# Forty-five late sorting stages move into the relational layer, the pairs' metadata into the table stage, and the long builds compare against a row of numbers in PSUM

## What was changed

The first 91 stages (k up to 13) stay ahead of layer 0. The 45 stages of k = 14 to 16, with six turns, are spread over the 26 passes of the relational layer's loop, at most two in a pass; their turns use PSUM bank 7. The metadata of the pairs is computed inside the table stage: integer fields before the loop, then limits, masks and the four products at chosen blocks. Both long builds of layer 0 take their row of numbers 0..127 from PSUM bank 7 (float32) instead of SBUF (bf16); layer 2 keeps the SBUF row. The relational layer's bias products share bank 6, and the table stage's products use banks 0 to 3. In layer 2 eleven pairs of a window are zeroed and ten copied by ScalarE, where it was ten and nine.

```diff
-            pair_steps(sort_all())
+            sort_to = sorting()
+            sort_to(EARLY_STAGES)
+            link(V.tensor_copy(bank(7, 0, P), lane[:, :]))
+
+            def numbers(layer):
+                return bank(7, 0, P) if layer == "l0" else iota_bf[:, 0:P]
...
-                    iota_bf[:, 0:P].unsqueeze(1).to_broadcast([P, GS, P]),
+                    numbers(layer).unsqueeze(1).to_broadcast([P, GS, P]),
                     node_loc_bf[:, ds(g * GS, GS)].unsqueeze(2).to_broadcast([P, GS, P]), ALU.is_equal)
...
-                        iota_bf[:, 0:P].unsqueeze(1).to_broadcast([P, GS, P]),
+                        numbers("l0").unsqueeze(1).to_broadcast([P, GS, P]),
                         src_lo[:, ds(g * GS, GS)].unsqueeze(2).to_broadcast([P, GS, P]), ALU.is_equal)
...
# VectorE, the relational layer's loop over b
                         .then_inc(S("rel1_read"), 1)
+                sort_to(stages_by[2 * b])
                 if b:
                     dve.wait_ge(S("rel1_folded"), b)
...
+                sort_to(stages_by[2 * b + 1])
...
# VectorE, the table stage
+            keys = sort_to(len(NETWORK))
+            pair_fields_of(keys)
             for b in range(BLOCKS):
...
+                if b == 0:
+                    pair_limits()
+                elif b < 5:
+                    pair_masks_of(b - 1)
+                elif b == 9:
+                    pair_numbers()
+                elif b == 13:
+                    pair_rows()
+                elif b == 17:
+                    pair_dst_of()
+                elif b == 21:
+                    pair_src_of()
...
# TensorE, the relational layer's loop, then the table stage
+                if b in turn_after:
+                    turn_keys(turn_after[b])
...
+                if b == 7:
+                    pe.wait_ge(S("step_of_tile"), 5)
+                    on_pairs([(j, tile_no_bf[:, a * 4 + j:a * 4 + j + 1].to_broadcast([TROW, P]))
+                              for j in range(4) for a in range(2)])
+                elif b == 11:
...
+                    on_pairs([(j, field(a, j)) for j in range(4) for a in (2, 3)])
+                elif b == 15:
...
+                    on_pairs([(j, field(1, j)) for j in range(4)])
+                elif b == 19:
...
+                    on_pairs([(j, field(0, j)) for j in range(4)])
...
# layer 2: TensorE zeroes, ScalarE copies
-                for a in range(0, CSTEP, 4):
+                for a in range(0, CSTEP + 1, 4):
...
-                    A.activation(window(super_parity(k, 2))[:, ds(at * P + P, (CSTEP - 1) * P)],
-                                 pair_sums(k - 2, 1), ACT.Copy).then_inc(S("pairs_copied"), 1)
+                    A.activation(window(super_parity(k, 2))[:, ds(at * P + P, CSTEP * P)],
+                                 pair_sums(k - 2, 1, CSTEP + 1), ACT.Copy).then_inc(S("pairs_copied"), 1)
```

More of the change, by code:

```diff
@@ L115, in gnn_kernel @@
         assert WINDOW * P + 2 * CSTEP * P <= at[0]
+        OVER = at[0] - 3 * CSTEPS
         w1_sb = carve(2 * NREL * F)
@@ L123, in gnn_kernel @@
         attr_split = work[:, EP // 32:EP // 32 * 5 // 2].bitcast(bf16)
-        pair_masks = work[:, 0:2 * CSTEPS].bitcast(bf16)
-        pair_valid = work[:, 2 * CSTEPS:3 * CSTEPS]
+        pair_masks = arena[:, OVER:OVER + 2 * CSTEPS].bitcast(bf16)
+        pair_valid = arena[:, OVER + 2 * CSTEPS:OVER + 3 * CSTEPS]
         w0_pq_sb = carve(2 * F)
@@ L385, in gnn_kernel, with turn_bank @@
             TURNS += [(before, 1 << k - 10), (before + k - 9, 1 << 8)]
+        NETWORK = [(k, j) for k in range(1, 17) for j in range(k - 1, -1, -1)]
+        EARLY_STAGES = sum(range(1, 14))
+        is_turned = lambda i: NETWORK[i][0] >= 10 and NETWORK[i][1] in (NETWORK[i][0] - 1, 8)
+        EARLY_TURNS = sum(map(is_turned, range(EARLY_STAGES)))
+        stages_by = []
+        turn_after = {0: EARLY_TURNS}
+        done, turned_so_far = EARLY_STAGES, EARLY_TURNS + 1
+        for half in range(2 * (BLOCKS + 1)):
+            if done < len(NETWORK) and not (half % 2 and is_turned(done)):
+                done += 1
+                if done < len(NETWORK) and is_turned(done):
+                    turn_after[half // 2 + 1] = turned_so_far
+                    turned_so_far += 1
+            stages_by.append(done)
+        assert done == len(NETWORK) and turned_so_far == len(TURNS)
+        def turn_bank(n):
+            return n % 2 if n < EARLY_TURNS else 7
         def super_parity(k, lag):
@@ L695, in copy_XT @@
                     act.wait_ge(S("xT_psum"), time * len(XG) + q + 1)
-                    A.activation(XT[0:F, q * 512:q * 512 + nb * P], bank(q % 2, 0, nb * P, F), func)\
+                    A.activation(XT[0:F, q * 512:q * 512 + nb * P], bank(q % 2 + (4 if time == 2 else 0), 0, nb * P, F),
+                                 func)\
                         .then_inc(S("xT"), 1)
@@ L758, in _, with copy_upper @@
                     .then_inc(S("wa"), 1)
-            for n, (swaps, w) in enumerate(TURNS):
+            def copy_upper(n):
+                swaps, w = TURNS[n]
                 act.wait_ge(S("sort_turned"), n + 1)
[L761 to L764, removed]
+                A.activation(halves_of(sorted_keys[swaps % 2], w)[1], halves_of(bank(turn_bank(n)), w)[1],
+                             ACT.Copy).then_inc(S("sort_upper"), 1)
+            for n in range(EARLY_TURNS):
+                copy_upper(n)
             def l0(o, k):
@@ L789, in _ @@
             copy_XT(1)
[L791 to L797, removed]
+            for b in range(BLOCKS):
+                q, nb = b // 3, XG[min(b // 3, len(XG) - 1)]
+                if b % 3 == 0 and q < len(XG):
+                    act.wait_ge(S("counts_T_psum"), q + 1)
+                    A.activation(bias_work[0:2 * NREL, 0:nb * P], bank(6, 0, nb * P, 2 * NREL), ACT.Copy)\
+                        .then_inc(S("counts_T"), 1)
+                elif b % 3 == 1 and q < len(XG):
+                    act.wait_ge(S("count_bias_psum"), q + 1)
+                    A.activation(node_h[:, q * 4 * F:(q * 4 + nb) * F], bank(6, 0, nb * F), ACT.Copy)\
+                        .then_inc(S("count_bias"), 1)
+                if b in turn_after:
+                    copy_upper(turn_after[b])
             ln_sqrt(1)
@@ L803, in _ @@
                 A.activation(rel_stage(b, 512, 1024),
-                             bank(2 + (b % 2) * 2 + 1), ACT.Copy).then_inc(S("rel_staged_a"), 1)
+                             bank(b % 2 * 2 + 1), ACT.Copy).then_inc(S("rel_staged_a"), 1)
+                if b == 1:
+                    act.wait_ge(S("pair_fields"), 1)
+                    A.activation(pair_fields[0:TROW, 0:4 * 512], ints_sb[0:TROW, :], ACT.Copy)\
+                        .then_inc(S("rounded"), 1)
             first_indices(rel_idx)
@@ L814, in l2 @@
                     wait_table(act)
-                    act.wait_ge(S("windows_clear"), 1)
                 if live(o, k, 2):
@@ L1093, in sort_signs, with sorting @@
                 link(V.tensor_tensor(signs[:, 8:14], signs[:, 0:6], signs[:, 1:7], ALU.mult))
-            def sort_all():
+            def sorting():
                 now = [0]
                 turns = [0]
+                passed = [0]
                 def exchange(w, mirrored=False, lower=None):
@@ L1112, in turned @@
                 def turned():
-                    dve.sem_inc(S("sort_ready"), 1)
                     turns[0] += 1
                     dve.wait_ge(S("sort_upper"), turns[0])
-                    return bank((turns[0] - 1) % 2)
+                    return bank(turn_bank(turns[0] - 1))
                 def signed(a):
@@ L1123, in signed, with ask_for_turn, sort_to, pair_fields_of @@
                                          ALU.mult))
-                signed(0)
[L1126 to L1142, removed]
+                def ask_for_turn(i):
+                    k, j = NETWORK[i]
+                    if j == k - 1:
+                        signed(k - 2)
+                    dve.sem_inc(S("sort_ready"), 1)
+                def sort_to(stage):
+                    for i in range(passed[0], stage):
+                        k, j = NETWORK[i]
+                        if k < 10:
+                            exchange(1 << j, mirrored=j == k - 1)
+                        elif is_turned(i):
+                            exchange(1 << (8 if j == 8 else k - 10), lower=turned())
+                        else:
+                            exchange(1 << (j - 9 if j > 8 else j))
+                        if i + 1 < len(NETWORK) and is_turned(i + 1):
+                            ask_for_turn(i + 1)
+                    passed[0] = max(passed[0], stage)
+                    return sorted_keys[now[0]]
+                signed(0)
+                return sort_to
+            ints_all = ints_sb[0:TROW, :]
+            lb_p = itmp[0:TROW, 512:516]
+            last_pair = small[0:TROW, 20:24]
+            first_pair, end_pair = small[0:TROW, 24:28], small[0:TROW, 28:32]
```

(88 more changed lines are left out.)

## The computation

```
x = layernorm(x + edge_mlp(x, src, dst, edge_attr))       # layer 0: relu([x[src], x[dst], attr] W1 + b1) W2 + b2, summed by dst
x = layernorm(x + relational(x, src, dst, type9))         # layer 1: 18 matrices, mean over the messages of a node
x = layernorm(x + typed(x, src, dst, type16))             # layer 2: h_rel = einsum("nf,rfo->rno"); msg = h_rel[type, src]; summed by dst
x = layernorm(x + gat(gat(gat(x))))                       # layer 3: softmax over the edges that reach a node
```

## The kernel as it stood

| what | value |
|---|---|
| span of the profiled execution; its own time | 2829.7 us; 2831.73 us |
| busy in the span: PE, DVE, ACT, POOL | 60%, 77%, 39%, 35% |
| fetches of layer 0 into the first ring, mean of 260 | 1101 ns |
| one fetch at 639.52 us, begun while DVE was in L1201 | 1.33 us |
| long builds in layer 0 and 2, L1201, 220 of 128x512 | 683 ns each |
| second long build of layer 0, L1239, 110 of 128x512 | 685 ns each |
| POOL idle in 150 to 300 us, ended by DVE (L1255) | 97.6 us |
| start of the table stage's products, and their length on the chain | 935.36 us, 43.19 us for 100 |
| last fetch of layer 0 that the chain waits for | 768.56 us |

### One profiled run, no edit

One profiled execution on the slowest core, in us unless ns is written; L12 is line 12 of the kernel. 1 busy time (PEld: TensorE's weight loads), 2 busy tenths in 40 slices (PEclk: granted clock), 3 DMA queues, 4 the chain that ended last, 5 costly groups with the idle time before them and its releaser, 6 DMA issues.

```text
span 2829.7 us, 43471 instructions
## 1 busy us (share of the span) xinstructions
PE 1710.7 (60%) x11105; PEld 1059.3 (37%) x11160; DVE 2185.6 (77%) x5677; ACT 1090.6 (39%) x1850; POOL 983.4 (35%) x952
## 2 busy tenths in 40 slices
PE   2016888877788755445545444367674677736666
PEld 1004666655554334333333344223332333312222
DVE  4876888766565599889899832488887888978988
ACT  2001223322210233333333233266674666836666
POOL 4722777777622077777777000000000000000000
PEclk8555677755565855555565566577786777967888
DMA  4100111111100422222222288333333333333332
GB/s 113 29 8 11 31 32 32 32 30 30 25 1 0 189 73 96 72 91 76 83 84 86 92 300 297 134 116 121 131 114 119 119 116 119 114 137 118 139 106 58
DMA packets 106251, 259.99 MB, mean 92 GB/s; under 512 B 45142, under 2 KB 61207, under 8 KB 103199
## 3 DMA queue, kind: packets, MB, share of 16 engines
q1 hardware_dynamic: 77855, 228.41, 22.7%
q0 software_dynamic: 28160, 28.89, 4.8%
HBM read 179.30 MB, written 77.90 MB: 91 GB/s over the span
## 4 chain that ended last, share of the span: by engine, by line
DVE 40%; PE 28%; issue 12%; POOL 9%; DMA 4%; ACT 3%; DVEq 3%; SPq 1%; POOLq 0%; ACTq 0%
PE PS L1892 9%; DVE arena L1346 8%; DVE arena L1430 8%; DVE arena L1452 6%; POOL rows_ring L641 5%; DVE arena L1462 5%; PE PS L1745 3%; POOL nA L641 3%; DMA arena<-pair_counts 2%; DVE arena L1109 2%; PE PS L1680 2%; PE PS L1677 2%; DVE arena L1110 2%; PE PS L1762 2%; PE PS L1849 1%
## 5 line engine op out<-in xcount | busy, mean ns | idle before, releaser
L1892 PE MATMUL PS<-arena,node_h 128*65 128x320 f32 x1000 | 390.2, 536 | 195.3 <-DVE arena L1462 194.6
L884 ACT ACTIVATE arena<-arena,node_cols 128x640 f32<-128x640 f32 x375 | 309.3, 825 | 259.8 <-DVE arena L1452 259.2
L1346 DVE TENSOR_SCALAR arena<-iota_bf,arena 128x128 bf16<-128x128 bf16 x2200 | 386.1, 289 | 30.0 <-PE PS L1786 28.5
L1452 DVE SCALAR_TENSOR_TENSOR arena<-arena,node_cols 128x640 f32<-128x640 f32 x375 | 329.5, 881 | 95.1 <-PE PS L1892 81.6
L641 POOL DMA_INDIRECT rows_ring<-src_rows,idx_ring x260 | 286.4, 1101 | 177.0 <-DVE nB L1255 98.2
L641 POOL DMA_INDIRECT rows_ring<-rel_rows,idx_ring x260 | 261.5, 1006 | 147.0 <-issue 79.0
L1892 PEld LDWEIGHTS PS<-arena,node_h 128*65 128x65 f32 x1000 | 150.9, 167 | 415.9 <-DVE arena L1462 305.8
L1462 DVE TENSOR_TENSOR arena<-arena 128x640 f32<-128x640 f32 x375 | 306.0, 819 | 0.0
L887 ACT ACTIVATE arena<-arena 128x640 f32<-128x640 f32 x375 | 276.3, 737 | 11.9
L1430 DVE CUSTOM_DVE_ANT_0 arena<-arena 128x3200 bf16<-128x3200 bf16 x75 | 261.4, 3486 | 8.4 <-ACT arena L856 6.6
L1892 PE MATMUL PS<-arena 128*65 128x320 f32 x500 | 197.1, 542 | 94.8 <-DVE arena L1462 94.3
(11 more groups left out here) (294 smaller groups left out, 3016.4 us busy)
## 6 DMA issues: line engine op xcount, KB each, us to landing
arena<-pair_counts SPq DMA_DIRECT2D x100, 800.0 KB, 4.4
arena<-edge_mask SPq DMA_DIRECT2D x75, 800.0 KB, 6.0
pair_counts<-arena SPq DMA_DIRECT2D x22, 1600.0 KB
edge_mask<-arena SPq DMA_DIRECT2D x25, 800.0 KB, 5.0
rel_rows<-arena SPq DMA_DIRECT2D x25, 512.0 KB, 2.6
arena<-attr_parts SPq DMA_DIRECT2D x440, 6.0 KB
rows_ring<-src_rows,idx_ring POOLq DMA_INDIRECT x260
rows_ring<-rel_rows,idx_ring POOLq DMA_INDIRECT x260
```

Source lines behind the costliest of these rows:

```text
L884: A.activation(w_slot(t), w_slot(t), ACT.Relu, bias=node_col(n, 3)[:, b:b + 1])\
L1346: i = V.tensor_scalar(pair_hot(k, a)[:, s * P:(s + 1) * P], iota_bf[:, 0:P], index[:, ds(g * CSTEP + s, 1)], None, ALU.is_equal)
L1452: V.scalar_tensor_tensor(out=w_slot(t), in0=rows[:, CHUNK * P:], scalar=node_col(n, 2)[:, b:b + 1], in1=rows[:, 0:CHUNK * P], op0=ALU.min, ...
L1892: i = T.matmul(bank(c % 2 * 2 + half, 0, 320, F + 1), node_hs[n % 2][:, b * (F + 2):b * (F + 2) + F + 1], w_slot(t)[:, half * 320:(half + ...
```

## On the chip

Change in run time: -3.5%.

The changed kernel takes 2737.47 us (median of four runs, 2729.44 to 2740.78) against 2834.43 us of the kernel before in the same session: a ratio of 0.9654, 95% interval 0.9629 to 0.9678, 97 us less. The profiled execution is the fastest of the four; it has a span of 2727.7 us, 102.0 us under the one before, so the table shows 5 us more than the medians do.

The account below looks back on a forecast made before the run. Bounds: VectorE's serial chain ahead of layer 0, GpSimd's fetches in layer 0, TensorE in relational loop and table stage. Terms: -85 - 28 + 13 + 19 + 3 = -78 us, so 2754 us; 8 in 10 between 2722 and 2790.

Parts of the forecast that it names:

- The earlier start of layer 0: Ahead of layer 0: with 45 sorting stages, turns, sign passes and metadata removed, layer 0 starts some 85 us sooner.
- The step that layer 0 ends with the fetches: Layer 0: once begun it ends with GpSimd's fetches, so an earlier start moves its end as much.
- The fetches: Layer 0: one long-build operand from PSUM saves about 0.085 us on each of some 363 fetches, counted as 28 us.
- The mechanism: Layer 0: vector operations with two SBUF operands hold GpSimd up; one operand from PSUM should remove most of that.
- The relational loop: Bound by TensorE; four more transposes per turn, VectorE nearly as full from sorting, and waits at turns: 13 us more.
- The exclusion of folds and exchanges: Relational loop: exchanges and GpSimd's folds exclude each other; part of the strongest slower case, near 2840 us; slower 0.03.
- The table stage: Bound by TensorE; 72 more products 12 us, masks overfilling four blocks about 1 us each, the rest 3: 19 us more.
- Layer 2: Wider zeroing and copying in layer 2, where VectorE is the fuller engine: 3 us more.

Follow-up runs that it names:

- putting the sum first: Changed kernel with VectorE's sum of the previous block ahead of each relational loop pass's sorting stages: 2735.52 us, ratio 0.9691 to the kernel before.

## Afterwards

### Why the prediction was right in direction and range, and where its terms missed

The forecast was 2754 us, 2722 to 2790; 2737.47 us lies inside, 17 us below the likeliest time. The main cause of the outcome has two parts of about the same size, and they add. With the moves alone (the row put back into SBUF) the kernel took 2776.16 us, a ratio of 0.9822 to the kernel before; with the row alone in the kernel before it took 2784.35 us, 0.9854; with both, 0.9654. The gains, 50 and 42 us against the kernel before of the same session, make 92 of the 97 us. That the sum came this close is in part luck: by the profiles layer 0 gave 23 us and layer 2 9 us more than forecast, and the two stages bound by TensorE took 11 us more.

The second point below reads this window of the kernel before (PE, PEld, DVE, ACT, POOL busy, then the granted clock, DMA):

```profile
350.00:450.00 100.00, 83.57 (x1052) 65.40 (x1050) 83.47 (x259) 30.61 (x95) 79.48 (x68) 0.73 0.15 31
```

- **The earlier start of layer 0 was forecast at 85 us and measured 83.1.** With all sorting stages put back ahead of it, layer 0 began 47.0 us later, so the 45 stages are 47 us of the 83 and the metadata is the rest. The step that layer 0 ends with the fetches, so that its end moves with its start, held while the fetches were long: with the moves alone layer 0 began 82.7 us earlier and took 523.1 us for 530.1. With the row in PSUM it held only in part. In the changed kernel layer 0 went on for 9.3 us after its last fetch had begun, as before; with all sorting stages put back its last fetch moved by 46.0 us with the start, but layer 0 then went on for 20.4 us, at a TensorE clock of 0.63 over the layer where the changed kernel had 0.70.
- **The fetches were forecast at 28 us, and layer 0 gave 51: this term was mis-sized.** The mechanism was right: with the row in SBUF, bf16 or float32, a fetch into the first ring took 1100 or 1112 ns in the mean, with the row in PSUM 995, and one begun inside a build took 1.26 us against 0.94. Over layer 0 of the kernel before, 106 of the 360 fetches began inside a long build and took 1.35 us in the mean; in the changed kernel 107 did, at 0.94 us, which makes 43 of the 51 us. The clock is no rival for their length: with all sorting stages put back, layer 0 had a clock of 0.63, as with the row in SBUF (0.62), and its fetches still took 0.97 us in the mean. The size was taken from the stretch of 550 to 650 us of the kernel before, where VectorE was busy 65% of the time and made 36 long builds, and a fetch took 1.07 us. From 350 to 450 us VectorE was at 83% and made 48, and a fetch took 79.48/68 = 1.17 us. Over layer 0 the mean was (236.6 + 108.0 + 55.6)/359 = 1.115 us and fell to (209.8 + 93.4 + 47.0)/360 = 0.973; 0.142 us on 360 fetches is 51 us, where 0.085 had been put. The Trainium skill, in its page "SBUF — State Buffer" under "Who interferes with whom", says that a VectorE instruction with two SBUF inputs contends with a GpSimd instruction that reads SBUF, and that one with at most one SBUF input, outside VectorE's two-port modes, does not; the trace agrees for a fetch that reads its indices from SBUF, 1.26 against 0.94 us.
- **The relational loop was forecast at 13 us more and measured 20.8.** The forecast priced the turns and VectorE's sorting, but held TensorE's clock fixed, and that step failed. With the row alone, and no sorting in the loop, the loop already took 114.5 us against 105.6, because TensorE fell from the full to the half clock earlier; so some 9 us came without any of the moved stages. The 11.9 us from there to 126.4 can be put together from the turns' 24 transposes, 6.2 us on TensorE, the collisions of fold and exchange, of which putting the sum first gave 4.4 us back, and about 1 us that is not assigned; no single run shows this sum. With all stages ahead of layer 0 the loop took 105.7 us, but at the old clock, so that run alone would have put the whole 20.8 us down to the sorting.
- **The exclusion of folds and exchanges, named as the way to lose, is real and small.** An exchange half begun inside a fold took 1.62 us in place of 0.42, and 0.42 again where it read one operand from PSUM. But most of the stretch filled time in which VectorE would have waited: with two thirds of it gone, the loop was 4.4 us shorter. The Trainium skill, in its page "SBUF — State Buffer" under "SBUF: two separate sides", calls the port pair of the two engines an exclusive lock held for a whole instruction; the trace agrees, as the exchange ends 0.28 us after the fold.
- **The table stage was forecast at 19 us more and measured 22.3.** The 72 products took 14.6 us for the 12 forecast, and the stage's own products 49.2 us for 43.2, as the clock stood at 0.62 and 0.69 in the 20 us behind the blocks that the masks overfill. In the five kernels that share this stage's code it took 88.9 to 95.0 us, so its size is known to some 6 us only.
- **Layer 2 was forecast at 3 us more and measured 6.4 less.** It took 620.7 to 634.1 us in the kernels run here; five of them share its code, the changed kernel's, and spread over that whole range. Neither the wider zeroing nor the difference is explained by a run.

### What to carry to other kernels

When GpSimd's fetches bound a stage, look for VectorE operations with two SBUF operands beside them: moving one operand into PSUM cost VectorE nothing here (683 to 682 ns a build) and, with nothing else changed, took 49 us off a stage of 530. Then look again at what ends the stage: with the fetches short, layer 0 took 479.1, 481.1, 484.4 and 489.2 us in four kernels at clocks of TensorE of 0.70, 0.68, 0.65 and 0.63, with fetches of 0.96 to 0.97 us in all of them. Price such interference from the stretch where both engines are full, not from one in which one already waits for the other. Work moved into a stage bound by another engine is not free: 83 us taken off an exposed chain were followed by 43 us more in two stages bound by TensorE, where turns, products and a lower clock all counted; some 9 us of that lower clock came also without the moved work.

### What the runs showed of the hardware that was not expected

TensorE stood at half its clock (0.50) for most of the relational loop, although its records show it busy 20.00 of 20 us there; the kernel before had the full clock in the loop's first 10 us, while the changed kernel (0.74 over them) and the one with the row alone (0.68) fell within them. Which of these a kernel gets moved the loop by 9 us with no change in its code, and what decides it was not tried. Holding up goes both ways between VectorE and GpSimd: a fetch of GpSimd lost 0.32 us beside a build, an exchange of VectorE 1.2 us beside a fold, and in both cases the loss was gone with one of VectorE's operands in PSUM (0.94 and 0.42 us).
